# Input tiles on TensorE, head projections by blocks of tokens, ternary compares shared out anew

## The diff under test

- First sequence: the normed input tiles are transposed on TensorE (eight 128x128 transposes into one bank of PSUM, evicted by ScalarE) in place of the transposing DMA; `l0_wq` and `l0_wkv` are loaded first, and the content projections come ahead of the rotary ones. The biases are loaded before the other constants.
- Second sequence: input tiles are loaded and normalized from before the last scores of block D on, in buffers of their own; only the transposing DMA waits for those scores.
- Head projections go by block of tokens (all seven pairs for one block, then the next), with squares of 512 columns, one bank per block for the sums, four banks for projections in place of two, and more V slots at the end.
- Attention: the mask product on VectorE is issued one step later (but for the first block of queries); the reciprocal is cut in four; in the first sequence ScalarE copies one of two outputs; the background is stepped 3 times per step instead of 2 (once where a mask is due behind the first block).
- Ternary weights: VectorE compares one of four half tiles that GpSimd compared; half of the scalings by `lnw` go to ScalarE; a shorter pause.
- Spectral weights: the job starts one token block later in block B and pauses before its first use of loads. Broadcast rows are loaded in block B's first product loop, and W2 in finer pieces. Routing products in block C start 9 us (of the schedule's own clock) later.

```diff
         s[1].free = [e]
+        p_tok[i] = e
+        if qb == 0:
+            emit_mask(i)
+
+    def emit_mask(i):
+
+        qb, c, kt, off, last = steps[i]
         if causal and kt >= 4 * qb:
-            dd = pt[j][:, :, off:off + 128]
+            dd = pt[i % 3][:, :, off:off + 128]
             tri = dims(k.tri, [[0, 2], [1, 128]])
-            e = k.tt(k.dve, dd, dd, tri, ALU.mult, [e, k.t_tri])
-        p_tok[i] = e
+            p_tok[i] = k.tt(k.dve, dd, dd, tri, ALU.mult, [p_tok[i], k.t_tri])
 
     def emit_pv(i):
         qb, c, kt, off, last = steps[i]
...
@@ -657,7 +669,11 @@
             return
         par = state["npair"] % 2
         state["npair"] += 1
-        w0 = k.copy(k.dve, stg[par][:, 0:512], k.ps(k.ob[0].idx), [tok, stg_free[par]])
+        if act_copy:
+            w0 = k.activ(stg[par][:, 0:512], k.ps(k.ob[0].idx), AF.Identity,
+                         after=[tok, stg_free[par]])
+        else:
+            w0 = k.copy(k.dve, stg[par][:, 0:512], k.ps(k.ob[0].idx), [tok, stg_free[par]])
         w1 = k.copy(k.dve, stg[par][:, 512:1024], k.ps(k.ob[1].idx), [tok, stg_free[par]])
         k.ob[0].free = [w0]
...
 
-        n, qb, toks, evac = state["late"]
+        n, qb, toks, evac, part = state["late"]
         if n > 0:
             state["late"][0] -= 1
             return
-        state["late"] = None
-        while k.zone["rec_used"]:
-            k.idle()
...
+            while k.zone["rec_used"]:
+                k.idle()
+            k.zone["rec_used"] = True
+
+        cols = slice(part * 128, (part + 1) * 128)
 
         def frec(e):
             with k.nc.allow_low_precision(reason="recip"):
-                return e.reciprocal(rec, sums)
+                return e.reciprocal(k.rec[0:16, cols], sums[:, cols])
         r = k.dve.put(frec, [toks, k.zone["rec"]])
+        if part < 3:
+            state["late"][4] += 1
+            return
+        state["late"] = None
         k.zone["sum"] = [r]
         k.side.add(finish(qb, r, evac))
 
     for i in range(len(steps)):
         emit_s(i)
...
+        if i >= 1 and steps[i - 1][0]:
+            emit_mask(i - 1)
         if i >= 2:
             emit_pv(i - 2)
         if state["late"]:
             emit_recip()
-        rs, rb = rate(steps[i][0], i)
+        rs, rb = rate(steps[i][0], i, causal and steps[i][2] >= 4 * steps[i][0])
         k.tick(0.55 + 0.55 * (512 - steps[i][3]) / 512, rs, rb)
+    emit_mask(len(steps) - 1)
     emit_pv(len(steps) - 2)
     emit_pv(len(steps) - 1)
     while state["late"]:
...
     oks = []
-    yield from k.pause(2.0)
+    yield from k.pause(7.0 if qb == NQB - 1 else 2.0)
     for c in range(8):
...
     at = A_KB[seq]
+    if seq == 0:
+
+        k.identb = k.bf(113, 128)
+        k.t_identb = k.dma(k.identb, d["c_ident"], k.landing(), q=k.gp)
+        wload("l0_wq", at["wq"], 8, 256)
+        yield
+        wload("l0_wkv", at["wkv"], 8, 256)
     wload("l0_wqr", at["wqr"], 8, 256)
-    yield
-    if seq == 0:
-        st["wstart"] = [st["x3"]]
     st["cosb"] = k.bf(at["cos"], S)
     st["sinb"] = k.bf(at["sin"], S)
     st["cos"] = k.dma(st["cosb"], d["c_cos"], land(k, "cos"), st["wstart"],
@@ -812,10 +840,11 @@
     st["sin"] = k.dma(st["sinb"], d["c_sin"], land(k, "sin"), st["wstart"],
                       q=k.gp)
     wload("l0_wkr", at["wkr"], 8, 256)
-    wload("l0_wq", at["wq"], 8, 256)
-    wload("l0_wkv", at["wkv"], 8, 256)
     if seq == 0:
         emit_late_consts(k)
+    else:
+        wload("l0_wq", at["wq"], 8, 256)
+        wload("l0_wkv", at["wkv"], 8, 256)
     wload("l0_wqc", at["wqc"], 2, 896)
 
...
     nmr = k.named("a_nmr", 4)
     xfree = [[st["wstart"]] for _ in range(4)]
-    bfree = [[start] for _ in range(4)]
+    bfree = [[st["wstart"]] for _ in range(4)]
...
         xfree[i] = [a]
+        s["free"] = [a]
         if t + 4 < NT:
             load(t + 4)
         yield
-        w = k.dmat(k.XT[:, :, tile_rows(t)], xb[i], bl[i], [a, start])
-        bfree[i] = [w]
+        while not start and seq:
+            yield True
+        if seq == 0:
+
+            yield from k.pause(1.5)
+            b = k.bank[6 + t % 2]
+            for dc in range(8):
+                ds = slice(dc * 128, (dc + 1) * 128)
+                tok = k.tr(k.psbf(b.idx)[:, ds], xb[i][:, ds], k.identb,
+                           [a, k.t_identb, b.free] if dc == 0 else (), dc == 7)
+            w = k.activ(k.XT[:, :, tile_rows(t)], v3(k.psbf(b.idx), 8, 128), AF.Identity,
+                        after=[tok])
+            b.free = [w]
+            bfree[i] = [tok]
+        else:
+            w = k.dmat(k.XT[:, :, tile_rows(t)], xb[i], bl[i], [a, start])
+            bfree[i] = [w]
         st["xin"][t] = w
         live.remove(t)
...
         first = emit_a_weights(k, 0)
         next(first)
-        while k.astate["xin"][2] is None:
+        emit_biases(k)
+        while k.astate["xin"][3] is None:
             k.idle()
         next(first, None)
...
+    state = {"n": 0, "ring": k.bank[0:6] if seq == 0 else list(k.bank)}
 
     def group(lhs, rhs, nk, after):
...
+        cs = slice(nq * 512, (nq + 1) * 512)
+        xts = [xin[t] for t in range(4 * nq, 4 * nq + 4)]
+        for part in ((content, rotary) if seq == 0 else (rotary, content)):
+            pe_stage1 = part(nq, cs, xts)
+        tr_done = state["tr"]
         if seq == 0 and nq == 1:
             k.bg.add(emit_quant_all(k))
...
     vtoks = []
+    vslots = [(k.bank[6], k.bank[7])]
...
-        i = state["nsq"] % 2
+    def norm_mm(c, nq, dst, tok, first, last):
+        i = state["nsq"] % 4
         state["nsq"] += 1
-        sq = k.tt(k.dve, sqb[i], dst[:, c, :], dst[:, c, :], ALU.mult, [tok, sqfree[i]])
+        d_ = dst[:, c, nq * 512:(nq + 1) * 512]
+        sq = k.tt(k.dve, sqb[i], d_, d_, ALU.mult, [tok, sqfree[i]])
+        nb = k.bank[nq % 2]
 
         def later():
-            for nq in range(4):
-                t_ = k.mm(k.ps(nq), k.e16[:, 14 - 2 * c:142 - 2 * c],
-                          sqb[i][:, nq * 512:(nq + 1) * 512], first, last,
-                          [sq, k.bank[nq].free, k.t_tri], nq == 3)
+            t_ = k.mm(k.ps(nb.idx), k.e16[:, 14 - 2 * c:142 - 2 * c], sqb[i], first, last,
+                      [sq, nb.free if first else [], k.t_tri], True)
             sqfree[i] = [t_]
             return t_
         return later
     qk = {}
+    reds = []
     for idx, (wname, bname, src, dst, rb) in enumerate((
             ("l0_wqc", "l0_bqc", cq, k.Q, "l0_bqr"),
             ("l0_wkc", "l0_bkc", ckv, k.K, "l0_bkr"))):
         sb = "l0_bq" if idx == 0 else "l0_bkv"
         wv_, wt = w[wname]
-        later = [norm_mms(7, dst, [tq[(rb, nq)] for nq in range(4)], True, False)]
...
+            cs = slice(nq * 512, (nq + 1) * 512)
+            later = [norm_mm(7, nq, dst, tq[(rb, nq)], True, False)]
+            for c in range(7):
                 b, tok = group(lambda kc: wv_[:, kc, c * 128:(c + 1) * 128],
                                lambda kc: src[:, kc, cs], 2, [tq[(sb, nq)], wt])
                 a = k.activ(dst[:, c, cs], k.ps(b.idx), AF.Gelu,
                             bias=k.bias[bname][:, c:c + 1],
                             after=[tok, start, pe_stage1, tr_done])
                 b.free = [a]
-                nc_ = 28 * idx + 4 * c + nq
+                later.append(norm_mm(c, nq, dst, a, False, c == 6))
+                if len(later) > 2:
+                    later.pop(0)()
+                nc_ = 28 * idx + 7 * nq + c
                 if nc_ >= 6 and nc_ % 5 == 0 and len(vtoks) < 11:
                     v_tile()
-            later.append(norm_mms(c, dst, a, False, c == 6))
-            later.pop(0)()
+            wdone = tok
+            if idx and nq == 3:
+                vslots += [(k.bank[4], k.bank[5]), (k.bank[2], k.bank[3])]
+            while later:
+                if len(vtoks) < NT - 3 and (nq == 3 or nq == 1):
+                    v_tile()
+                t_ = later.pop(0)()
+            m = k.red(nmax[idx][:, nq:nq + 1], k.ps(nq % 2)[0:16, :], ALU.max, [t_])
+            k.bank[nq % 2].free = [m]
+            reds.append(m)
         qk[idx] = a
-        wdone = tok
-        t_ = later.pop(0)()
-        m = k.red(nmax[idx], v3(k.pall[0:16, 0:2048], 4, 512), ALU.max, [t_])
-        for nq in range(4):
-            k.bank[nq].free = [m]
 
     k2 = k.named("a_k2m", 1)[0:16, :]
-    m1 = k.red(k2, nmax[1], ALU.max, [m])
+    m1 = k.red(k2, nmax[1], ALU.max, reds)
     pr = k.named("a_pr", 64)
     pr16 = pr[0:16, :]
     m2 = k.ts(k.dve, nmax[0], nmax[0], k2, None, ALU.mult, after=[m1])
     m3 = k.tt(k.dve, v3(pr16, 4, 16), dims(nmax[0], [[1, 4], [0, 16]]),
               dims(k.i16[0:16, :], [[0, 4], [1, 16]]), ALU.mult, [m2, k.t_i16])
+
+    while len(vtoks) < NT - 3:
+        v_tile()
     tok = k.mm(k.ps(0)[:, 0:64], k.ones[0:16, :], pr16, True, True,
                [m3, k.t_ones, k.bank[0].free], True)
     nb32 = k.named("a_nb", 32)
```

(118 more changed lines are left out.)

15 lines of the change are left out of this document (4 added, 11 removed).

## The program it belongs to

```python
# block A: latent attention, causal, with rotary parts
cq, ckv = gelu(x @ wq + bq), gelu(x @ wkv + bkv)          # 1024 -> 256
q = gelu(concat([cq @ wqc + bqc, rope(x @ wqr + bqr)]))   # 896 + 128
k = gelu(concat([ckv @ wkc + bkc, rope(x @ wkr + bkr)]))
v = ckv @ wv + bv
x = x + ln(causal_softmax(q k^T / 8) v @ wo + bo)         # input: ln(x)
# block B: ternary feed-forward, h = 4096
t(W) = sign(W) * min(round(abs(W) / mean(abs(W))), 1)
x = x + ln(ln(gelu(ln(x) @ t(W_fc).T)) @ t(W_proj).T)
# block C: attention with q and k through a spectral filter (a 64x64 map per head)
# block D: three routed networks (16 leaves of 64) give q, k, v of one head of 1024
```

## Where the time went without the edit

| | |
|---|---|
| time, median of 3 runs | 5098.64 us |
| profiled execution, its time | 5095.15 us |
| its span (slowest core) | 5093.6 us |
| cores, first to last instruction | 5078.2 to 5093.6 us |
| mean granted TensorE clock of the core | 0.955 |
| TensorE busy | 4596.6 us, 90% |
| ScalarE busy | 2467.9 us, 48% |
| VectorE busy | 2313.8 us, 45% |
| GpSimd busy | 1119.9 us, 22% |
| chain that ended last | TensorE 73%, VectorE 11%, DMA 5%, ScalarE 4%, issue 3%, GpSimd 3% |

### Its profile

One profiled execution on the slowest core, in us unless ns is written; L12 is line 12 of the kernel. 1 busy time (PEld: TensorE's weight loads), 2 busy tenths in 40 slices (PEclk: granted clock), 3 DMA queues, 4 the chain that ended last, 5 costly groups with the idle time before them and its releaser, 6 DMA issues.

```text
span 5093.6 us, 56340 instructions; the slowest of 8 cores (5078.2 to 5093.6 us)
## 1 busy us (share of the span) xinstructions
PE 4596.6 (90%) x20692; PEld 1766.6 (35%) x20692; DVE 2313.8 (45%) x3839; ACT 2467.9 (48%) x2843; POOL 1119.9 (22%) x1123
## 2 busy tenths in 40 slices
PE   4688787999999998999998898999999998999999
PEld 2222224444422222444443222444442222244444
DVE  4787755455112343434474554555511234343445
ACT  2466651233298887122224788233329878812221
POOL 1037742234211200023110101334321110001300
PEclk9778898999999999999999899999999999999999
DMA  8656554333133422231260211533311112132102
GB/s 180 168 166 201 181 165 154 127 108 111 43 65 67 78 79 58 89 83 28 62 190 12 69 57 61 188 112 110 110 44 30 38 51 71 42 104 65 46 34 91
DMA packets 335207, 476.00 MB, mean 93 GB/s; under 512 B 194590, under 2 KB 233696, under 8 KB 325216
## 3 DMA queue, kind: packets, MB, share of 16 engines
q1 hardware_dynamic: 307568, 431.80, 28.1%
q0 software_dynamic: 27376, 40.60, 5.1%
HBM read 383.93 MB, written 99.09 MB: 95 GB/s over the span
## 4 chain that ended last, share of the span: by engine, by line
PE 73%; DVE 11%; DMA 5%; ACT 4%; issue 3%; POOL 3%; SPq 1%; DVEq 0%; ACTq 0%; POOLq 0%
PE pall L190 73%; ACT arena L201 4%; DVE arena L217 3%; DVE arena L204 2%; DVE arena L214 2%; POOL arena L204 1%; DMA arena<-l0f_wfcT 1%; POOL arena L208 1%; DVE cols L221 1%; DMA arena<-arena 1%; DMA arena<-x_in 1%; DVE cols L537 1%; DVE cols L538 1%; SPq L233 1%; DMA arena<-l0f_w2T 1%
## 5 line engine op out<-in xcount | busy, mean ns | idle before, releaser
L190 PE MATMUL pall<-arena 128*128 128x512 bf16 (+4 forms) x20668 | 4593.1, 385 | 479.5 <-DVE arena L204 111.3
L190 PEld LDWEIGHTS pall<-arena 128*128 128x128 bf16 (+3 forms) x20668 | 1762.3, 100 | 3304.0 <-issue 1782.3
L201 ACT ACTIVATE arena<-pall,cols 128x1024 bf16<-128x1024 f32 (+3 forms) x2096 | 1969.4, 1012 | 1018.6 <-PE pall L190 1011.8
L204 DVE TENSOR_TENSOR arena<-arena 128x512 f32<-128x512 f32 (+5 forms) x980 | 659.6, 678 | 901.3 <-ACT arena L201 715.4
L201 ACT ACTIVATE arena<-pall 128x512 bf16<-128x512 f32 (+1 forms) x432 | 278.2, 644 | 1241.3 <-PE pall L190 1241.1
L204 POOL TENSOR_TENSOR arena<-arena 128x512 f32<-128x512 f32 (+1 forms) x472 | 561.1, 1190 | 865.5 <-ACT arena L201 431.8
L204 POOL TENSOR_TENSOR cols<-cols 128x1 f32<-128x1 f32 (+2 forms) x282 | 190.0, 674 | 1851.6 <-DVE cols L208 1538.8
L217 DVE COPY arena<-pall 128x512 f32<-128x512 f32 (+1 forms) x258 | 165.2, 681 | 424.7 <-PE pall L190 423.1
L217 DVE CAST arena<-pall 128x512 bf16<-128x512 f32 (+1 forms) x160 | 118.5, 741 | 447.6 <-PE pall L190 447.4
L217 POOL CAST arena<-arena 64x512 bf16<-64x512 f32 (+1 forms) x136 | 83.5, 614 | 909.7 <-DVE arena L217 848.4
L208 POOL TENSOR_SCALAR arena<-arena,cols 128x512 bf16<-128x512 f32 x128 | 227.3, 1787 | 40.5 <-DMA arena<-l0f_wfcT 19.4
(11 more groups left out here) (55 smaller groups left out, 551.5 us busy)
## 6 DMA issues: line engine op xcount, KB each, us to landing
arena<-wfc_scr SPq DMA_DIRECT2D x64, 1024.0 KB, 5.5
z_scr<-arena SPq DMA_DIRECT2D x96, 512.0 KB, 2.6
arena<-z_scr SPq DMA_DIRECT2D x96, 512.0 KB, 4.1
arena<-x_in SPq DMA_DIRECT2D x64, 512.0 KB, 5.6
arena<-l0f_wfcT SPq DMA_DIRECT2D x64, 512.0 KB, 4.9
arena<-l0f_w2T SPq DMA_DIRECT2D x64, 512.0 KB, 4.4
arena<-w_scr SPq DMA_DIRECT2D x8, 2048.0 KB, 15.0
arena<-wqf_scr SPq DMA_DIRECT2D x64, 256.0 KB, 2.6
```

The costliest lines, as they stand in the source:

```text
L190: return self.pe.put(lambda e: e.matmul(out, lhsT, rhs, start=start, stop=stop), after, signal)
L201: lambda e: e.activation(out, in_, func, bias=bias, scale=scale), after)
L204: return q.put(lambda e: e.tensor_tensor(out, a, b, op), after)
```

## On the chip

New time over old: 0.9777, so faster.

The changed kernel takes 4983.58 us where the kernel before takes 5097.09 us: the ratio is 0.9777, 95% interval 0.9754 to 0.9799, about 113 us less.

The account below looks back on a forecast made before the run. TensorE was taken as the bound, through its idle time and clock. Terms 24 + 10 + 28 + 12 + 30 + 16 + 20 = 140 us, counted at 80%, about 112 us, gave 4985 us, range 4920 to 5045.

Parts of the forecast that it names:

- The start: Before the first projection: input tiles transposed on TensorE and l0_wq loaded first; first product at about 24 us, net 24 us.
- the flat cut: Over the whole sum: only 80% of 140 us counted, about 112 us, since some waits would be replaced by others.
- Later routing products: DMA waits left after the first product: routing products placed later hide 30 of 48 us.
- The smoother end of that stage: End of the first stage: a smoother end saves perhaps 10 us.
- Heads by token block: Head projections, with four banks and more V slots: about 14 us from each of two sequences, 28 us.
- Masks and sums: Waits for VectorE: later masks, and weight sums that finish earlier, save another 12 us.
- ternary stage: Ternary weights: moving GpSimd's compares and VectorE's copies evens the two out, fewer gaps raise the clock; 20 us.
- The spectral job: Pause before the spectral job: saves the 15.7 us wait for a memset, counted as 16 us.
- The way to end slower: VectorE's 32 more compares (20 us) delay masks and evictions, transposes and ScalarE copies eat the early start; about 5125 us, chance 0.02.

## Afterwards

### Why the prediction was right in its total and wrong in its parts

**The total.** Forecast were 4985 us, 112 us less, in the range 4920 to 5045: terms of 140 us, of which a fifth was taken off because some waits would only be replaced by others. Measured were 4983.58 us, about 113 less. The agreement is partly chance. The start and the first stage, forecast at 34 us, gave 28. The terms for heads, masks, ternary and spectral weights, 76 us together, gave some 14 in the stages where they lie. Blocks C and D, for which one term of 30 stood, gave 70. So 69 us too much and 40 too little left about the 28 us that the flat cut took off.

**The main cause.** The gain comes mostly from work that is placed later in TensorE's order, so that what it reads has landed: blocks C and D give 70 of the 112 us. In the kernel before, a routing product was put among the products of blocks C and D as soon as its inputs were on their way, and TensorE, which runs its program in order, stopped 2.9 to 7.4 us for a transposing DMA eight times. Starting these products 9 us later takes 45 us out of C and D when done alone in the kernel before (about 5052 us, ratio 0.9924), and taking only that out of the changed kernel brings 5040 us, 49 us back by the ratios to the kernel before (0.9874 against 0.9777). C's attention was 630.0 and 635.1 us before, 606.1 and 606.8 after, 626.9 and 627.6 with all of the change but this pause.

**Later routing products, forecast 30 us.** Right in mechanism, and the largest term, but too small: 45 to 63 us in the stages of C and D. What failed is that only the waits were counted, and not all of them. The eight waits are 44.9 us. Behind one of 4.4 us the clock stood at 0.50 and TensorE did 14 products in 6 us in place of 29; with the clock behind them the eight cost 63 us, an estimate.

**Not forecast at all: the reciprocal in four parts.** The sum had no term for it. It starts the side work behind it (the next queries' products, then the finishing of a block of queries) three attention steps later. With it in one piece again, and the last finishing's pause back at 2 us, the kernel took 5016.84 us: C's attention was 615.7 and 615.8 us in place of 606.1 and 606.8, with two waits of 3 us for weights that in the changed kernel cost 0.8 us at most, though the load goes out at the same time. How the two edits share this was not tried. The gain overlaps with that of the later routing products: taken out one by one, they cost 26.5 and 63 us in C and D, together more than the 70 that these blocks gained.

**The start, forecast 24 us and 10 more in the first stage.** Near: the first product came at 27.3 us (24 forecast, 58.1 before), 30.8 us earlier, of which the first stage gave 3.1 back, waiting 5.5 and 10.0 us for two weights: 27.7 us in place of 34. The smoother end of that stage did not make up for those waits. With transposing DMAs for the input and everything else new, the first product came at 50.6 us and the span was 17.1 us longer, though the ratio, 0.9794, is within the noise of 0.9777. The transposes cost less than the 0.1 us each that were put in: 8 of them took 0.61 us inside the stream, and 80 stood there in place of the 96 put in.

**Heads by token block, forecast 28 us.** This step was wrong. It took the 111.3 us that TensorE waits for VectorE's line 204 (squares, masks, V tiles) as something that a new loop order removes; the row is 134.0 us after, and 106.3 with the old loop put back. The first sequence's heads became 8.3 us longer, the second's 4.8 shorter, and with the old loop put back the ratio to before is 0.9778, that of the whole change 0.9777. ScalarE waits (51.5 us with the old loop, 38.4 with the new) were exchanged for VectorE waits. What it gave lies elsewhere and is small: the 45 us around the first products of the second sequence's attention run at clock 0.81, at 0.59 with the old loop put back and at 0.51 before, and that attention is 11.5 us shorter than before, of which 3.9 go with the loop.

**Masks and sums 12 us, ternary stage 20 us.** Of these 32 us, 7.4 are seen in the first attention, and at most the 7.6 in the second sequence's that do not go with the head loop. GpSimd did get free (97.4 to 76.5 us of 127), but the clock there only went from 0.86 to 0.87, and in the first attention TensorE's waits for ScalarE took the place of those for VectorE's copies: 2.9 and 22.1 us before, 26.5 and 1.6 after. The step that failed is that an even load of VectorE and GpSimd would close TensorE's gaps.

**The spectral job, forecast 16 us.** The 15.7 us wait for a memset is gone, and the first sequence's block B is only 2.4 us shorter, the second's 5.9 longer. Moving the broadcast rows put six DMAs, 6.3 us of issue, ahead of the second half of W2 (the second ternary weights) in the queue, and TensorE waits 13.2 and 14.9 us for it. With W2 ahead of the rows the kernel took 4965.23 us (ratio 0.9725 against 0.9777), and block B was 9.4 and 0.6 us shorter than in the changed kernel.

**The way to end slower** (VectorE held up by 32 more compares) did not come: its busy time in the ternary window fell from 99.5 to 96.9 us.

**What stays open.** The first attention's share is small beside its spread: with the same instructions it took 462 to 472 us in several of these kernels. How much of its 7.4 us each moved compare, copy or mask gave was not tried. Nor was the late start of the loads, to which the rest of the second sequence's wait for W2 (6.8 us with W2 ahead of the rows) is put down.

### What to carry to other kernels

On an engine that runs its program in order, look at the waits of side work that stands among main work: starting it a few steps later can be worth more than the wait (63 us for 44.9 us of waits here, an estimate), since the clock behind the stop comes back too. When loads are moved, look at what stands behind them in the same queue, because a wait that was saved at one place can be paid at the next. A wait charged to an engine need not go away by a new loop order when that engine still has the same work to do; here it grew.

### What the runs showed of the hardware

A wait in the middle of dense products cost more than itself: in the kernel before, the granted clock of the 7 us behind a stop was 0.57 after 4.18 us of waiting, 0.61 after 4.38 us and 0.81 after 7.41 us. Eight 128x128 bf16 transposes inside a stream of products took 0.61 us, 0.08 us each, and the first sixteen 2.04 us, 0.13 each; a single one lasted 0.22 us (the median of 128), so they overlap. The Trainium skill, "TensorE: Matmul & The Clock Gate", section "Part 4: PE-mode transpose", gives about 390 ns for one alone and about 275 ns in a kernel; the 0.22 us of this trace is shorter, and the measurement decides. With the input turned by transposing DMAs, three of them issued while loads were under way held their queue for 25 us; in a quieter stretch of the changed kernel one held it for 1.2 us.
